# Pairs of state blocks added by an accumulating DMA, half as many blocks summed on TensorE, scans in place

## The edit

h becomes a ring of eight steps and takes over drive's place: GpSimd writes the drive into it and VectorE scans it in place. Once both steps of a pair are scanned, GpSimd issues a DMA that adds the second step's four blocks (1 MB) to the first's, within SBUF; it does so at even steps, after the drive of the step four later. TensorE then sums only the first slot of each pair, and does so at the last step of a group and at the second step of the next. y is taken two steps later than before, and the output product, the norm and the convolution, z, SiLU and B parts move one or two steps later. The drive of a step waits until the pair that held its slot is summed.

```diff
@@ -29,26 +29,28 @@
     NQ = NS // Q
     STEPS = NQ * G
     SCANS = STEPS * Q
-    RING = 2 * Q
+    SLOTS = 8
+    RING = SLOTS * Q
+    PAIRS = STEPS // 2
     S = SEQ // T
     NT = NBATCH * S
 
 
 
     TURN_STEP = 0
-    OUT_STEPS = (1, 2)
-    XH_STEPS = (3, 4, 5, 6)
-    Z_STEPS = (7, 8)
-    B_STEP = 10
+    OUT_STEPS = (3, 4)
+    XH_STEPS = (4, 5, 6, 7)
+    Z_STEPS = (8, 9)
+    B_STEP = 11
     DT_STEPS = (11, 12, 13, 14)
-    SILU_STEP = 9
-    NORM_STEP = 3
-    ROOT_STEP = 4
-    NEWTON_STEP = 5
-    SCALE_STEP = 6
+    SILU_STEP = 10
+    NORM_STEP = 5
+    ROOT_STEP = 6
+    NEWTON_STEP = 7
+    SCALE_STEP = 8
     DELTA_STEPS = (14, 15, 0, 1)
     DU_STEPS = (14, 15, 4, 8)
-    X_STEP = 6
+    X_STEP = 9
     assert NBATCH == 2 and STEPS == 16 and G == 4 and KM == 2
 
     ctx = ExitStack()
@@ -86,8 +88,8 @@
         du = sb("du", [P, 2, T])
         b_rows = sb("b_rows", [NS, T])
         b_all = sb("b_all", [P, NS, T])
-        drive = sb("drive", [P, 2, Q, T])
-        h = sb("h", [P, 2, Q, T])
+
+        h = sb("h", [P, SLOTS, Q, T])
         state = sb("state", [P, 2, G, NS])
         r = sb("r", [P, 2, TB, DM])
         stats = sb("stats", [P, TB, 6])
@@ -139,6 +141,7 @@
         drive_done = sem("drive_done")
         scanned = sem("scanned")
         saved = sem("saved")
+        paired = [sem(f"paired{j}") for j in range(SLOTS // 2)]
         summed = sem("summed")
         y_skip = sem("y_skip")
         y_done = sem("y_done")
@@ -153,6 +156,7 @@
         x1_stored = sem("x1_stored")
         sp_passed = sem("sp_passed")
         dve_passed = sem("dve_passed")
+        pool_passed = sem("pool_passed")
 
         block = ctx.enter_context(nc.Block())
 
@@ -265,6 +269,12 @@
                 nc.gpsimd.tensor_tensor(du[:, g % 2, :], delta[:, b, g, :], u[:, b, g, :], ALU.mult
                                         ).then_inc(du_done, 1)
 
+            def pair(n, i):
+
+                pool.wait_ge(scanned, SCANS * n + Q * i + 2 * Q)
+                pool.sem_inc(pool_passed, 1)
+                nc.gpsimd.dma_start(h[:, i % SLOTS], h[:, i % SLOTS + 1], accum_op=ALU.add).then_inc(paired[i % SLOTS // 2], 16)
+
             take_delta(0, 0, 0)
             take_du(0, 0, 0)
             take_delta(0, 0, 1)
@@ -278,12 +288,17 @@
                         pool.wait_ge(du_done, G * n + g + 1)
                     if g == 0:
                         pool.wait_ge(b_loaded[q], 16 * n + 16)
+
+                    wait(pool, summed, Q * (PAIRS * n + i // 2 - SLOTS // 2 + 1))
                     for k in range(0, Q, 2):
-                        wait(pool, scanned, SCANS * n + Q * i + k + 2 - RING)
                         nc.gpsimd.tensor_tensor(
-                            drive[:, i % 2, k:k + 2], b_all[:, q * Q + k:q * Q + k + 2, :],
+                            h[:, i % SLOTS, k:k + 2], b_all[:, q * Q + k:q * Q + k + 2, :],
                             du[:, g % 2:g % 2 + 1, :].broadcast_to([P, 2, T]), ALU.mult
                         ).then_inc(drive_done, 1)
+                    if i % 2 == 0 and i >= 4:
+                        pair(n, i - 4)
+                    elif i % 2 == 0 and not is_first(s, b):
+                        pair(n - 1, i - 4 + STEPS)
                     for j in range(G):
                         if i == DELTA_STEPS[j]:
                             if j >= 2:
@@ -304,6 +319,8 @@
                                                 .broadcast_to([P, TB, DM]), ALU.add).then_inc(x_used, 1)
 
             for_tiles(pool, tile)
+            for i in (STEPS - 4, STEPS - 2):
+                pair(NT - 1, i)
 
         @block.scalar
         def _(act):
@@ -473,6 +490,17 @@
                                               start=(k == 0), stop=(k == G - 1))
                 mm.then_inc(out_full, 1)
 
+            def add_states(n, g, part):
+
+                if part == 0:
+
+                    wait(pe, y_done, G * n + g - 1)
+                slot = (4 * g + 2 * part) % SLOTS
+                pe.wait_ge(paired[slot // 2], 16 * (2 * n + g // 2 + 1))
+                for k in range(Q):
+                    nc.tensor.matmul(ysum[g % 2][:], ident[:], h[:, slot, k, :], start=(part == 0 and k == 0),
+                                     stop=(part == 1 and k == Q - 1)).then_inc(summed, 1)
+
             pe.wait_ge(weights_in, WEIGHTS)
             pe.wait_ge(ident_ready, 1)
             for i in range(STEPS):
@@ -493,15 +521,15 @@
                         out_part(n - 1, 1 - b, half)
                     if not is_last(s, b):
                         front_part(n + 1, 1 - b, i, s + b)
-                    if q == 0:
-
-                        wait(pe, y_done, G * n + g - 1)
-                    for k in range(Q):
-                        pe.wait_ge(scanned, SCANS * n + Q * i + k + 1)
-                        nc.tensor.matmul(ysum[g % 2][:], ident[:], h[:, i % 2, k, :], start=(q == 0 and k == 0),
-                                         stop=(q == NQ - 1 and k == Q - 1)).then_inc(summed, 1)
+                    if q == NQ - 1:
+                        add_states(n, g, 0)
+                    elif q == 1 and g > 0:
+                        add_states(n, g - 1, 1)
+                    elif q == 1 and not is_first(s, b):
+                        add_states(n - 1, G - 1, 1)
 
             for_tiles(pe, tile)
+            add_states(NT - 1, G - 1, 1)
             for half in range(2):
                 pe.wait_ge(residual, 2 * (NT - 2) + half + 1)
                 out_part(NT - 1, 1, half)
@@ -536,7 +564,7 @@
                                             ).then_inc(sp_used, 1)
 
             def take_y(n, b, g):
-                dve.wait_ge(summed, SCANS * n + Q * NQ * (g + 1))
+                dve.wait_ge(summed, Q * (PAIRS * n + 2 * g + 2))
                 nc.vector.scalar_tensor_tensor(ysum[g % 2][:], u[:, b, g, :], d_skip[:, g:g + 1], ysum[g % 2][:],
                                                ALU.mult, ALU.add).then_inc(y_skip, 1)
                 dve.wait_ge(y_skip, G * n + g + 1)
@@ -544,7 +572,7 @@
                 nc.vector.tensor_tensor(zs[:, b, g, :], ysum[g % 2][:], zs[:, b, g, :], ALU.mult).then_inc(y_done, 1)
 
             def tail_part(t, b, i):
-                if i == 0:
+                if i == 2:
                     take_y(t, b, G - 1)
                 if i - 1 in OUT_STEPS:
                     half = OUT_STEPS.index(i - 1)
@@ -592,19 +620,18 @@
                         st = q * Q + k
                         if k % 2 == 0:
                             dve.wait_ge(drive_done, 2 * (STEPS * n + i) + k // 2 + 1)
-                        wait(dve, summed, SCANS * n + Q * i + k + 1 - RING)
                         dve.wait_ge(decay_done, SCANS * n + Q * i + k + 1)
-                        nc.vector.tensor_tensor_scan(h[:, i % 2, k, :], decay[k][:], drive[:, i % 2, k, :],
+                        nc.vector.tensor_tensor_scan(h[:, i % SLOTS, k, :], decay[k][:], h[:, i % SLOTS, k, :],
                                                      state[:, b, g, st:st + 1], ALU.mult, ALU.add
                                                      ).then_inc(scanned, 1)
                     dve.wait_ge(scanned, SCANS * n + Q * i + Q)
-                    nc.vector.tensor_reduce(state[:, b, g, q * Q:(q + 1) * Q], h[:, i % 2, :, T - 1:T],
+                    nc.vector.tensor_reduce(state[:, b, g, q * Q:(q + 1) * Q], h[:, i % SLOTS, :, T - 1:T],
                                             mybir.AxisListType.X, ALU.add).then_inc(saved, 1)
                     if not is_first(s, b):
                         tail_part(n - 1, 1 - b, i)
                     if i > 0 and not is_last(s, b):
                         front_part(n + 1, 1 - b, i - 1)
-                    if q == 0 and g > 0:
+                    if q == 2 and g > 0:
                         take_y(n, b, g - 1)
 
             for_tiles(dve, tile)
@@ -1148,7 +1175,7 @@
     from concourse import mybir as _mybir
     from concourse.bass_utils import run_bass_kernel_spmd as _run
 
-    nc = _bacc.Bacc("TRN2", target_bir_lowering=False, num_devices=1)
+    nc = _bacc.Bacc("TRN2", target_bir_lowering=False, num_devices=1, dynamic_dma_scratch_size=2048)
     arrays, ins = {}, {}
     for name in inputs:
         a = _np.ascontiguousarray(inputs[name])
```

## The computation

```python
D_MODEL, D_STATE, D_CONV, D_INNER = (256, 16, 4, 512)   # x is (2, 4096, 256) float32
...
def step(h, inp):
    d_t, b_t, u_t = inp
    dA = jnp.exp(d_t[:, :, None] * A)
    dBu = d_t[:, :, None] * b_t[:, None, :] * u_t[:, :, None]
    h = dA * h + dBu
    return (h, h.sum(-1))
h0 = jnp.zeros((bsz, d_inner, d_state), x.dtype)
_, ys = jax.lax.scan(step, h0, (jnp.swapaxes(delta, 0, 1), jnp.swapaxes(Bmat, 0, 1), jnp.swapaxes(xh, 0, 1)))
y = jnp.swapaxes(ys, 0, 1) + xh * D
y = y * jax.nn.silu(z)
return y @ W_out + b_out
```

## Where the time went without the edit

| | |
|---|---|
| median of 3 runs | 3255.17 us (3253.2 to 3257.23) |
| profiled execution, its own time | 3254.03 us |
| span of its profile | 3252.2 us |
| TensorE matmul, weight load busy | 91%, 56% |
| VectorE busy | 67% |
| ScalarE busy | 53% |
| GpSimd busy | 43% |

### One profiled run, no edit

One profiled execution on the slowest core, in us unless ns is written; L12 is line 12 of the kernel. 1 busy time (PEld: TensorE's weight loads), 2 busy tenths in 40 slices (PEclk: granted clock), 3 DMA queues, 4 the chain that ended last, 5 costly groups with the idle time before them and its releaser, 6 DMA issues. The chain is left out here.

```text
span 3252.2 us, 35007 instructions
## 1 busy us (share of the span) xinstructions
PE 2968.3 (91%) x10290; PEld 1828.7 (56%) x10290; DVE 2173.9 (67%) x2925; ACT 1717.8 (53%) x2663; POOL 1394.9 (43%) x664
## 2 busy tenths in 40 slices
PE   6889888988988988898899869999999999999998
PEld 2334333433433433343344248888888888888887
DVE  3899889989988988988899953333333333333333
ACT  4657656665665666566566443333333333333333
POOL 2878768877876877877788700000000000000000
PEclk9999999999998999999999989999999999999999
DMA  2101101110110110111011040000000000000000
GB/s 100 46 20 60 64 13 60 59 46 27 59 65 7 65 59 33 39 59 65 7 59 59 7 164 1 14 14 14 13 13 13 13 13 13 13 13 13 13 14 14
DMA packets 58563, 117.08 MB, mean 36 GB/s; under 512 B 11328, under 2 KB 46912, under 8 KB 50240
## 3 DMA queue, kind: packets, MB, share of 16 engines
q1 hardware_dynamic: 58432, 115.72, 10.6%
HBM read 98.40 MB, written 17.30 MB: 36 GB/s over the span
## 5 line engine op out<-in xcount | busy, mean ns | idle before, releaser
L283 POOL TENSOR_TENSOR drive<-b_all,du 128x1024 f32<-128x1024 f32 x512 | 1200.8, 2353 | 397.4 <-DVE h L597 396.8
L597 DVE TENSOR_TENSOR_SCAN h<-decay,state,drive 128x512 f32<-128x512 f32 x1024 | 1229.7, 1263 | 91.9 <-ACT decay L399 72.1
L501 PE MATMUL ysum<-h,ident 128*128 128x512 f32 x2048 | 972.5, 610 | 41.5 <-DVE h L597 35.5
L399 ACT ACTIVATE decay<-delta,a_neg 128x512 f32<-128x512 f32 x1024 | 688.1, 686 | 426.2 <-DVE h L597 420.4
L501 PEld LDWEIGHTS ysum<-h,ident 128*128 128x128 f32 x2048 | 383.0, 195 | 600.4 <-issue 341.0
L879 PE MATMUL bank<-act_b_split,h_w_split 128*128 128x512 f32 x2048 | 466.9, 389 | 0.0
L879 PE MATMUL bank<-act_a_split,h_w_split 128*128 128x512 f32 x2048 | 466.8, 389 | 0.0
L999 ACT ACTIVATE raw_split<-bank,s_h 128x512 f32<-128x512 f32 x256 | 179.7, 702 | 488.8 <-PE bank L879 488.7
L879 PEld LDWEIGHTS bank<-act_a_split,h_w_split 128*128 128x128 f32 x2048 | 384.4, 188 | 79.8
L879 PEld LDWEIGHTS bank<-act_b_split,h_w_split 128*128 128x128 f32 x2048 | 384.4, 188 | 79.8
L1051 DVE TENSOR_TENSOR act_b_split<-raw_split,act_b_split 128x512 fp32r<-128x512 f32 x128 | 88.6, 692 | 361.1 <-ACT act_b_split L1001 361.1
(11 more groups left out here) (89 smaller groups left out, 2349.1 us busy)
## 6 DMA issues: line engine op xcount, KB each, us to landing
b_all<-b_scratch SPq DMA_DIRECT2D x64, 1024.0 KB, 4.8
x_tok<-in_L_attn_x SPq DMA_DIRECT2D x16, 512.0 KB, 3.9
x_scratch<-r SPq DMA_DIRECT2D x16, 512.0 KB, 6.5
stage_split<-in_L_ffn_h_w SPq DMA_DIRECT2D x16, 512.0 KB, 7.0
x_tok<-x_scratch SPq DMA_DIRECT2D x16, 512.0 KB, 4.4
out<-r SPq DMA_DIRECT2D x16, 512.0 KB, 3.2
stage_split<-in_L_ffn_w_w SPq DMA_DIRECT2D x16, 128.0 KB, 2.8
w_in<-in_L_attn_W_in SPq DMA_DIRECT2D x1, 1024.0 KB, 5.2
```

Of the source, the lines that this page charges most:

```text
L283: nc.gpsimd.tensor_tensor(drive[:, i % 2, k:k + 2], b_all[:, q * Q + k:q * Q + k + 2, :], du[:, g % 2:g % 2 + 1, :].broadcast_to([P, 2, T] ...
L399: nc.scalar.activation(decay[k][:], delta[:, b, g, :], ACT.Exp, scale=a_neg[:, g, q * Q + k:q * Q + k + 1]).then_inc(decay_done, 1)
L501: nc.tensor.matmul(ysum[g % 2][:], ident[:], h[:, i % 2, k, :], start=(q == 0 and k == 0), stop=(q == NQ - 1 and k == Q - 1)).then_inc(sum ...
L597: nc.vector.tensor_tensor_scan(h[:, i % 2, k, :], decay[k][:], drive[:, i % 2, k, :], state[:, b, g, st:st + 1], ALU.mult, ALU.add).then_i ...
```

## Expected

The prediction took VectorE's scans to bound the recurrence; 80 us lost at tile starts and some 10 us behind the last scan, less 56 us saved, made it 30 us slower: 3285 us, range 3205 to 3400.

## Timing with the edit

Change in run time: +6.3%.

The changed kernel takes 3460.16 us (median) against 3254.18 us measured beside it: ratio 1.0629, 95% interval 1.0609 to 1.0650. It is 206 us slower. The profiled execution took 3458.1 us, its span is 3456.3 us. One of the four executions took 7488.14 us; it is not in the ratio, and why it took that long is not known.

A forecast was written before the change was run, and what follows sets the result against it.

The forecast's parts named there:

- VectorE set the pace in the recurrence: Recurrence, 600 to 1700 us: VectorE's scans busy 743.3 us, idle before them 58.4 us; TensorE's sums never hold a scan.
- 3.5 us a tile saved: Waits of 3.03 us before y and 4.79 us before a scan shrink: 56 us saved over 16 tiles.
- a new path at a tile's start: From VectorE's correction to four sums, 18 to 20 us against 15.4 us of scans: 5 us a tile lost, 80 us.
- The add's landing: Accumulating DMA of a 1 MB pair: 8 to 10 us with the issue, against 4.8 us for a plain load.
- The sum of these terms: Whole kernel: 80 us and some 10 us lost, 56 us saved, net 30 us slower, 3255 + 30 = 3285 us.
- What it adds is a path at each tile's start.: Tile start, the only added cost listed: 80 us lost in all, some 10 us more behind the last scan.
- 8 MB of adds a tile could fill the queues: DMA queues in the recurrence: the adds could fill them and take the time to 3400 us; no chance of its own.

## Looking back

### Why the prediction was wrong

The cause of the measured outcome: a 128x4 op of VectorE, the add of epsilon in the norm, was held until GpSimd's run of back-to-back ops ended, for 11.7 us a tile. It took 170 ns before, and 187.7 us in all after, of the 206 us lost. With this one op done by ScalarE and all the rest of the change in place, the kernel took 3277.9 us instead of 3460.2.

- The prediction had VectorE set the pace in the recurrence, so that freeing TensorE frees an engine that waits. Right: TensorE's matmul time fell by 323 us, and even without the held op the kernel was 24 us slower than before.
- It had 3.5 us a tile saved, 56 us in all, from the waits before a scan and before y in the steps around SiLU. Right in kind, and too large. The decay wait there went from 4.79 us to 2.83 in most tiles, and all idle before scans fell by 24.4 us. The waits for that y fell from 36.1 to 18.0 us over the run, about 1.2 us a tile still. Together that is 42.5 us.
- It had a new path at a tile's start: VectorE's correction of the last delta, GpSimd's last delta, a drive, the DMA, four sums of 3.8 us, then y; 18 to 20 us in all, and 80 us lost with 10 us more behind the last scan. The path was there and longer, the loss somewhat smaller. In the tile below the correction starts at 679.77. Timelines of GpSimd, TensorE and VectorE, changed kernel; the last line is the decay wait after SiLU (start us, us, engine, line):

```profile
681.53 1.55 POOL L261 TENSOR_TENSOR delta<-delta,sp_ln 128x512 f32<-128x512 f32 x1
682.75 4.94 POOL L294 TENSOR_TENSOR h<-b_all,du 128x1024 f32<-128x1024 f32 x2
687.35 1.18 POOL L276 DMA_DIRECT2D h<-h  x1
...
694.63 6.38 PE L501 MATMUL ysum<-h,ident 128*128 128x512 f32 x8 [5.86 <-DMA h<-h]
...
701.05 0.75 DVE L568 SCALAR_TENSOR_TENSOR ysum<-u,d_skip,ysum 128x512 f32<-128x512 f32 x1 [5.58 <-PE ysum L501]
...
775.00 4.81 DVE L624 TENSOR_TENSOR_SCAN h<-decay,state,h 128x512 f32<-128x512 f32 x4 [2.83 <-ACT decay L416]
```

The sum is ready at 701.01, 21.2 us after the correction began. The four sums take 6.38 us of it. TensorE had stood idle for 5.86 us, and its granted clock was 0.50 from 694.6 to 698 us, the lower of its two levels (1.2 and 2.4 GHz). At the start of 15 of the 16 tiles these sums took 5.4 to 6.6 us. In the one tile where the clock was full they took 3.70 us, and y did not wait:

```profile
1070.51 3.70 PE L501 MATMUL ysum<-h,ident 128*128 128x512 f32 x8 [3.78 <-DMA h<-h]
```

Over the 12 tile starts between 190 and 1600 us the waits for y sum to 43 us, 3.6 us a tile; an estimate from the length of the sums in each puts 24 us of it down to their slowness. Over the run the waits for this y went from 1.0 to 72.0 us, 12.8 us of it behind the last scan.
- The add's landing, put at 8 to 10 us with the issue. About right: it is 7.3 us from issue to landing, and 0.9 us of GpSimd for most issues.
- The sum of these terms, 3285 us. Its own terms (80 + 10 - 56) give 34 us, written as 30. Measured they are about 29 us (72.0 - 1.0 - 42.5), and without the hold the kernel took 3277.9 us, 24 us above the one before. That the two agree so well is in part luck: the hold of a second 128x4 op got shorter by 19.5 us there, and the feed-forward part took some 15 us longer, and neither was in the sum.
- The step that failed is that the list was taken as complete: "What it adds is a path at each tile's start." It counted GpSimd's work as that engine's own load, and put at nothing, without a reason, what a GpSimd that no longer pauses does to VectorE. That term measured 185.0 us (the add of epsilon, 187.7 against 2.7). The trace of before had two signs: 397.4 us of idle before the drives, a short pause in most steps, and a 128x4 product of VectorE (L570) at 2088 ns, where its like took 162. With h at eight steps the pause before the drives fell to 8.5 us, and the norm's step, moved from 3 to 5, met a run of GpSimd in 15 of 16 tiles. With the eight-step ring and no DMA at all, the add still took 10.9 us and the kernel 3413.0 us.
- "In the other direction, 8 MB of adds a tile could fill the queues": not what happened, though the time came out above the 3400 us that went with it. The adds' packets take 19.0% of the engines' span, and all DMA together kept the engines 45% busy over the recurrence. Taking the DMA away, with all blocks summed on TensorE again, gave only 47 us.

With one wait added that keeps GpSimd two steps ahead at most, as before, the op was cured (170 ns) and nothing gained (3463.4 us): the DMAs, queued behind its drives, came late, and the waits for the sums before y went from 90.0 to 222.9 us. Two other 128x4 ops were held for some 2 us each.

The Trainium skill, "SBUF — State Buffer", section "Who interferes with whom", says that VectorE and GpSimd share one pair of SBUF ports as an exclusive lock, which a VectorE op with two SBUF inputs, or a one-input op in a two-port mode, contends for with GpSimd, and that whoever issues second blocks. The held op fits, in both forms (11731 ns with one tensor input, 11715 with two), if the one-input form ran in such a mode, which no run here shows. The Trainium skill has the lock held "for the whole instruction"; by that, a hold would end with one GpSimd multiply, 2.4 us. The two ops of some 2 us with GpSimd kept back agree, and so do 5 of 16 tiles with the ring and no DMA (2.2 us). In the changed kernel it lasted through a whole run of ops, up to 14.19 us, and the measurement decides. That the ports are what is fought over is inferred from the Trainium skill and the coincidence of the ends; no run here sees the ports.

What stays open: what lets a hold end between two ops of GpSimd or last through a run of them; and why the feed-forward part took 13 to 15 us longer, with the change and also with the add on ScalarE, with the ring and no DMA, and with GpSimd kept back. In the changed kernel 10 us of it stand before TensorE's input products, with no releaser in the profile.

### What to carry to other kernels

Before an engine is given more room to run ahead, look for short ops of the other engine that it may hold: their mean time, against ops of the same size, shows whether they are held today, and the producer's pauses may be what keeps it short. Such an op on the critical engine goes to one that isn't held (moving it to ScalarE was worth 182 us here). On an engine that was given less to do, look at the granted clock of the work that is on the path: the sums at a tile's start took 6 us instead of 3.7. And where a DMA's issue stands in an engine's order behind other work, pacing that engine delays the DMA: both have to be looked at together.

### What the runs showed of the hardware

- A VectorE op of 128x4 elements with its operands in SBUF was held for 14.19 us, through six ops of GpSimd and until 0.04 us after the last. In another run, with the ring and no DMA, it was held up to 26.69 us, but in 5 of 16 tiles only 2.2 us, between two multiplies back to back. With a constant and with a second tensor as operand it was held alike.
- In the kernel before, and with GpSimd kept two steps ahead at most, no op of GpSimd ran during this add in any tile, and it took 170 ns each time. VectorE's scans, 128x512 with the decay in PSUM, kept at 1263 ns whether GpSimd ran or not.
- A DMA that adds 1 MB of float32 within SBUF landed in 7.3 us (6.8 to 8.9), against 4.8 us for a plain load of 1 MB in the kernel before; beside it, that load took 7.9 us.
- TensorE's granted clock over the recurrence was 0.96 with the engine busy for 88% of it, and 0.82 with 63%. After 5.86 us of idle, eight products of 128x512 took 6.38 us, with a granted clock of 0.50 over the first 3.4 us; at full clock they took 3.70 us.
